# Adding the attention masks and the projection bias on VectorE in PSUM instead of with TensorE matmuls

## The edit

The masks are kept as one 128x256 bf16 tile; VectorE adds it in PSUM to the outer 256 columns of a head's scores (128 columns at the two ends of a sequence), waits until that is complete, and then takes the row maximum. The bias is spread over 128 partitions once, in the prologue (two matmuls and one VectorE copy); VectorE adds it while it moves the projection out of PSUM, and ScalarE only copies the swapped halves of qk inside SBUF. The two bias matmuls of a tile and up to 16 mask matmuls are gone. The diff, cut to its core:

```diff
-    c["mask0"] = np.where(jc >= i, 0.0, NEGM).astype(bf16)
-    c["mask2"] = np.where(jc <= i, 0.0, NEGM).astype(bf16)
+    c["mask"] = np.concatenate([np.where(jc >= i, 0.0, NEGM), np.where(jc <= i, 0.0, NEGM)],
+                               axis=1).astype(bf16)
...
+            e.wait_ge(Vbe, 1)
+            for nb in range(2):
+                mm = e.matmul(out=bank(2 + nb), lhsT=onesrowb[:],
+                              rhs=beff[0:1, nb * 512:(nb + 1) * 512], start=True, stop=True)
+            mm.then_inc(Tbe, 1)
...
                 for k in range(8):
-                    e.matmul(out=pS[half][:], lhsT=xn2T[:, k * 128:(k + 1) * 128],
-                             rhs=wqkv_sb[:, k, cols], start=(k == 0), stop=False)
-                mm = e.matmul(out=pS[half][:], lhsT=onesrowb[:], rhs=beff[0:1, cols],
-                              start=False, stop=True)
+                    mm = e.matmul(out=pS[half][:], lhsT=xn2T[:, k * 128:(k + 1) * 128],
+                                  rhs=wqkv_sb[:, k, cols], start=(k == 0), stop=(k == 7))
...
-                                  start=True, stop=(c == 1))
-                    if c == 0:
-                        mm = e.matmul(out=out[:, 0:128], lhsT=ident[:], rhs=tabs["mask0"][:],
-                                      start=False, stop=True)
-                    if c == 2:
-                        mm = e.matmul(out=out[:, 256:384], lhsT=ident[:], rhs=tabs["mask2"][:],
-                                      start=False, stop=True)
+                                  start=True, stop=True)
                 mm.then_inc(Tsim, 1)
...
-            def move_qk(t):
-                e.wait_ge(Tqk, t + 1)
-                src = by_head(pS[0][:])
-                dst = by_head(qk2[:])
-                e.copy(out=dst[:, :, 0:64], in_=src)
-                e.copy(out=dst[:, :, 64:96], in_=src[:, :, 32:64])
-                e.copy(out=dst[:, :, 96:128], in_=src[:, :, 0:32]).then_inc(Sqk, 1)
-
-            def move_v(t):
-                e.wait_ge(Tv, t + 1)
-                e.copy(out=by_head(vaug[t % 3][:])[:, :, 0:64], in_=by_head(pS[1][:])).then_inc(Sv, 1)
+            def swap_halves(t):
+                e.wait_ge(Vqk, t + 1)
+                heads = by_head(qk2[:])
+                e.copy(out=heads[:, :, 64:96], in_=heads[:, :, 32:64])
+                e.copy(out=heads[:, :, 96:128], in_=heads[:, :, 0:32]).then_inc(Sqk, 1)
...
-                if t + 1 < NT:
-                    move_qk(t + 1)
                 if tp >= 0:
                     move_attn(tp)
                 if t + 1 < NT:
-                    move_v(t + 1)
+                    swap_halves(t + 1)
 
...
+            e.wait_ge(Tbe, 9)
+            e.tensor_copy(out=bias[:], in_=pF[:, 1024:2048]).then_inc(Vbe, 1)
...
                 e.wait_ge(Tsim, i + 1)
                 if i >= 3:
                     e.wait_ge(Sx, i - 2)
+
+                if cs == [0, 1]:
+                    chained(e.tensor_tensor(out=pS[h % 2][:, 0:128], in0=pS[h % 2][:, 0:128],
+                                            in1=mask[:, 0:128], op=OP.add))
+                elif cs == [1, 2]:
+                    chained(e.tensor_tensor(out=pS[h % 2][:, 256:384], in0=pS[h % 2][:, 256:384],
+                                            in1=mask[:, 128:256], op=OP.add))
+                elif len(cs) == 3:
+                    outer = pS[h % 2][:].rearrange("p (w n) -> p w n", n=128)[:, 0:3:2, :]
+                    chained(e.tensor_tensor(out=outer, in0=outer,
+                                            in1=mask[:].rearrange("p (w n) -> p w n", n=128),
+                                            op=OP.add))
+                settle()
                 e.tensor_reduce(out=nmax[i % 3][:], in_=pS[h % 2][:, lo:hi], axis=AX.X, op=OP.max,
                                 negate=True).then_inc(Vmax, 1)
 
...
+            def take_qk(t):
+                if t == 0:
+                    e.wait_ge(Vbe, 2)
+                e.wait_ge(Tqk, t + 1)
+                e.tensor_tensor(out=by_head(qk2[:])[:, :, 0:64], in0=by_head(pS[0][:]),
+                                in1=by_head(bias[:, 0:512]), op=OP.add).then_inc(Vqk, 1)
+
+            def take_v(t):
+                e.wait_ge(Tv, t + 1)
+                e.tensor_tensor(out=by_head(vaug[t % 3][:])[:, :, 0:64], in0=by_head(pS[1][:]),
+                                in1=by_head(bias[:, 512:1024]), op=OP.add).then_inc(Vv, 1)
...
                     weigh(tp, 1)
+                if t + 1 < NT:
+                    take_qk(t + 1)
+                    take_v(t + 1)
+                if tp >= 0:
...
```

More of the change, by code:

```diff
@@ L118, in build_nc @@
         tabs = {k: sb("t_" + k, [128, 128], BF16)
-                for k in ("rq0", "rq1", "rq2", "rk", "mask0", "mask2")}
+                for k in ("rq0", "rq1", "rq2", "rk")}
+        mask = sb("mask_s", [128, 256], BF16)
+        bias = sb("bias_s", [128, D], F32)
         wmean = sb("wmean", [128, 8], F32)
@@ L192, in build_nc @@
         Th = S("Th"); Sh = S("Sh")
-        Tqk = S("Tqk"); Tv = S("Tv"); Sqk = S("Sqk"); Sv = S("Sv")
+        Tqk = S("Tqk"); Tv = S("Tv"); Vqk = S("Vqk"); Sqk = S("Sqk"); Vv = S("Vv")
         Tq = S("Tq"); Vq = S("Vq"); Vrot = S("Vrot")
@@ L198, in build_nc @@
         Tout = S("Tout"); Vy = S("Vy")
-        LDC_ALL = 16 * (len(tabs) + 6)
+        LDC_ALL = 16 * (len(tabs) + 7)
         mats = ((wgT, wg_sb), (wuT, wu_sb), (wdT, wd_sb))
@@ L237, in sync_engine @@
                 e.dma_start(out=tabs[k][:], in_=cap[k]).then_inc(LdC, 16)
+            e.dma_start(out=mask[:], in_=cap["mask"]).then_inc(LdC, 16)
             e.dma_start(out=ident[:], in_=cap["identb"]).then_inc(LdC, 16)
@@ L348, in project @@
                     if t:
-                        e.wait_ge(Sqk, t)
+                        e.wait_ge(Vqk, t)
                 elif t:
-                    e.wait_ge(Sv, t)
+                    e.wait_ge(Vv, t)
                 cols = slice(half * 512, (half + 1) * 512)
                 for k in range(8):
-                    e.matmul(out=pS[half][:], lhsT=xn2T[:, k * 128:(k + 1) * 128],
-                             rhs=wqkv_sb[:, k, cols], start=(k == 0), stop=False)
-                mm = e.matmul(out=pS[half][:], lhsT=onesrowb[:], rhs=beff[0:1, cols],
-                              start=False, stop=True)
+                    mm = e.matmul(out=pS[half][:], lhsT=xn2T[:, k * 128:(k + 1) * 128],
+                                  rhs=wqkv_sb[:, k, cols], start=(k == 0), stop=(k == 7))
                 mm.then_inc(Tv if half else Tqk, 1)
@@ L384, in scores @@
                     if tp + 1 < NT:
-                        e.wait_ge(Sqk, tp + 2)
+                        e.wait_ge(Vqk, tp + 2)
                 elif h == 1:
                     if tp + 1 < NT:
-                        e.wait_ge(Sv, tp + 2)
+                        e.wait_ge(Vv, tp + 2)
                 else:
@@ L458, in output @@
                 mm.then_inc(Tout, 1)
-            e.wait_ge(Vbe, 1)
             turn_xn(0)
@@ L575, in scalar_engine @@
             move_xn(0)
-            move_qk(0)
-            move_v(0)
+            swap_halves(0)
             move_xq(0)
@@ L833, in vector_engine @@
             quantise_x(0)
+            take_qk(0)
+            take_v(0)
             for t in range(NT + 1):
```

## The program it belongs to

```python
xn = (x - mu) * jax.lax.rsqrt(var + LN_EPS) * ln_g + ln_b
qkv = xn @ w_qkv.T                     # ln_b @ w_qkv.T is the projection bias
qk, v = jnp.split(qkv, 2, axis=-1)     # queries and keys share qk; 8 heads of 64
...
sim = jnp.einsum('bwie,bwje->bwij', bq, bk)      # 128 x 384 for each head and window
mask = (bq_k[:, None, :] - ws > b_t[:, :, None]) | (b_t[:, :, None] > bq_k[:, None, :] + ws) | pad_mask[:, None, :]
sim = jnp.where(mask[None], NEG, sim)
attn = jax.nn.softmax(sim, axis=-1)
out = jnp.einsum('bwij,bwje->bwie', attn, bv)
...
gate = jax.nn.silu(_bitlinear(x, w_gate)); up = _bitlinear(x, w_up)
return _bitlinear(gate * up, w_down)
```

## Baseline

| what | value |
|---|---|
| time, median of 3 runs | 3890.9 us (3890.86 to 3891.96) |
| the profiled execution's own time, its span | 3919.42 us, 3917.9 us |
| busy over the span: TensorE, VectorE, ScalarE | 91%, 58%, 42% |
| TensorE from 2000 to 2500 us, granted clock | 499.53 us busy of 500, 1.00 |
| VectorE and ScalarE from 2000 to 2500 us | 285.95 us and 233.24 us busy |
| one pass, between two starts of L313 | 2000.93 to 2056.04 |
| eight up matmuls, from the first start to the next group's | 2048.69 to 2050.42 |
| eight projection matmuls and their bias, the same | 2038.74 to 2040.88 |
| idle time of VectorE listed between 2018.80 and 2028.15 | none |
| from a row maximum's end to its exponential's start (head 1) | 2021.21 to 2021.35 |
| mean exponential of 128x384 from 2000 to 2600 us | 585 ns |

### Profiler output for the unedited kernel

One profiled execution on the slowest core, in us unless ns is written; L12 is line 12 of the kernel. 1 busy time (PEld: TensorE's weight loads), 2 busy tenths in 40 slices (PEclk: granted clock), 3 DMA queues, 4 the chain that ended last, 5 costly groups with the idle time before them and its releaser, 6 DMA issues.

```text
span 3917.9 us, 67339 instructions; the slowest of 8 cores (3886.0 to 3917.9 us)
## 1 busy us (share of the span) xinstructions
PE 3572.7 (91%) x23274; PEld 1852.5 (47%) x23340; DVE 2281.6 (58%) x3965; ACT 1654.7 (42%) x2753; POOL 0.2 (0%) x4
## 2 busy tenths in 40 slices
PE   1004999999999999999999999999999999999998
PEld 0002555555555555555555555555555555555454
DVE  5997655555555655565555655556555655556453
ACT  0001444444444444444444444444444444444343
POOL 0000000000000000000000000000000000000000
PEclk6557999999999999999999999999999999999889
DMA  7772000000000000000000000000000000000000
GB/s 239 248 244 75 17 33 33 32 18 33 33 33 17 33 33 33 30 20 33 33 33 22 29 33 33 33 17 33 33 33 23 28 33 33 33 17 33 33 12 23
DMA packets 39978, 180.72 MB, mean 46 GB/s; under 512 B 5091, under 2 KB 5092, under 8 KB 36836
## 3 DMA queue, kind: packets, MB, share of 16 engines
q1 hardware_dynamic: 39652, 176.41, 13.2%
HBM read 142.85 MB, written 33.55 MB: 45 GB/s over the span
## 4 chain that ended last, share of the span: by engine, by line
PE 91%; DVE 5%; issue 2%; DMA 2%; ACT 0%; SPq 0%; DVEq 0%; ACTq 0%
PE pF L376 23%; PE pF L440 23%; PE pF L368 23%; PE pS L354 6%; PE pF L455 3%; PE pT L333 3%; PE pT L409 2%; PE pS L393 2%; DVE stage L661 1%; DVE stage L664 1%; DVE wsums L643 1%; DMA stage<-wgT 1%; PE pF L423 1%; PE pS L356 1%; PE pT L313 1%
## 5 line engine op out<-in xcount | busy, mean ns | idle before, releaser
L440 PE MATMUL pF<-wd,hqT 128*128 128x512 fp8e4 x4096 | 995.9, 381 | 0.7 <-ACT hqT L532 0.7
L368 PE MATMUL pF<-wg,xqT 128*128 128x512 fp8e4 x4096 | 976.4, 382 | 1.4 <-ACT xqT L526 1.4
L376 PE MATMUL pF<-wu,xqT 128*128 128x512 fp8e4 x4096 | 976.4, 382 | 0.0
L761 DVE SCALAR_TENSOR_TENSOR h_sb<-pF,xst,gsb 128x512 f32<-128x512 f32 x512 | 384.4, 751 | 588.4 <-PE pF L376 588.3
L376 PEld LDWEIGHTS pF<-wu,xqT 128*128 128x128 bf16 x4096 | 392.3, 98 | 429.4 <-issue 23.2
L532 ACT ACTIVATE hqT<-pT,decode 128x512 bf16<-128x512 int16 x512 | 351.6, 687 | 545.8 <-PE pT L333 545.7
L368 PEld LDWEIGHTS pF<-wg,xqT 128*128 128x128 bf16 x4096 | 381.4, 98 | 370.4 <-issue 21.4
L590 ACT ACTIVATE gsb<-pF,xst 128x512 f32<-128x512 f32 x512 | 351.9, 687 | 483.0 <-PE pF L368 482.3
L440 PEld LDWEIGHTS pF<-wd,hqT 128*128 128x128 bf16 x4096 | 369.9, 98 | 337.3 <-issue 15.9
L565 ACT COPY expT<-pT 128x384 bf16<-128x384 bf16 (+1 forms) x512 | 241.9, 472 | 431.5 <-PE pF L423 383.6
L800 DVE TENSOR_REDUCE nmax<-pS 128x1 f32<-128x384 f32 (+1 forms) x512 | 277.6, 542 | 122.1 <-PE pS L401 107.1
(11 more groups left out here) (86 smaller groups left out, 2930.0 us busy)
## 6 DMA issues: line engine op xcount, KB each, us to landing
xb<-x SPq DMA_DIRECT2D x64, 512.0 KB, 5.0
xr<-x SPq DMA_DIRECT2D x64, 512.0 KB, 4.2
y<-xr SPq DMA_DIRECT2D x64, 512.0 KB, 2.8
stage<-wgT SPq DMA_DIRECT2D x11, 2048.0 KB, 23.4
stage<-wuT SPq DMA_DIRECT2D x11, 2048.0 KB, 10.9
stage<-wdT SPq DMA_DIRECT2D x11, 2048.0 KB, 11.3
stage<-wqkvT SPq DMA_DIRECT2D x2, 2048.0 KB, 13.8
stage<-woutT SPq DMA_DIRECT2D x1, 2048.0 KB, 24.0
```

The costliest lines, as they stand in the source:

```text
L368: mm = e.matmul(out=bank(2 * n + 2), lhsT=xqT[t % 2][:, k * 128:(k + 1) * 128], rhs=wg_sb[:, k, n * 512:(n + 1) * 512], start=(k == 0), st ...
L376: mm = e.matmul(out=bank(2 * n + 3), lhsT=xqT[t % 2][:, k * 128:(k + 1) * 128], rhs=wu_sb[:, k, n * 512:(n + 1) * 512], start=(k == 0), st ...
L440: e.matmul(out=bank(nb), lhsT=hqT[:, k * 128:(k + 1) * 128], rhs=wd_sb[:, k, nb * 512:(nb + 1) * 512], start=(k == 0), stop=False)
L761: e.scalar_tensor_tensor(out=h_sb[:, n * 512:(n + 1) * 512], in0=bank(2 * n + 3), scalar=xst[t % 3][:, 26:27], in1=g_sb[n % 2][:], op0=OP. ...
```

## Timing with the edit

About level: a run takes 0.3% more time than it did.

| what | before | after |
|---|---|---|
| time, median | 3892.0 us | 3903.8 us |
| ratio of after to before | | 1.003, 95% interval 1.002 to 1.004 |
| the profiled execution's own time, its span | 3919.42, 3917.9 us | 3904.95, 3903.4 us |
| busy over the span: TensorE, VectorE, ScalarE | 91%, 58%, 42% | 90%, 66%, 41% |
| one pass, mean of over 50 passes on core 0 | 55.06 us | 55.26 us |

The account below looks back on a forecast made before the run. TensorE was taken to bound every pass; head 7's scores about 1.4 us late, less 0.1 and 0.8 us saved, made about +0.4 us a pass, +25 us over 62 tiles, plus one or two; forecast 3912 us, range 3865 to 3945.

Parts of the forecast that it names:

- TensorE bounds the kernel, and removals shorten the pass: Every pass: TensorE busy 499.53 of 500 us; work leaving it shortens the pass unless another engine then holds it up.
- A pair of mask matmuls is worth 0.11 us of TensorE a head: Attention scores: a mask matmul takes 0.06 us start to start; 16 masks are 0.9 us a pass, the last pair 0.1.
- VectorE has room on average, but not here: VectorE runs without a gap from the last chunk's product to head 5's row maximum and statistics, 2018.80 to 2028.15 us.
- The size of an add: Each head's mask add on VectorE costs 0.59 us; heads 1 to 5 push head 5's maximum back by 2.9 us.
- The slack of 1.45 us: Between head 5's maximum and head 7's scores, sharing a bank: 1.45 us spare, so these scores come about 1.4 us later.
- The sum: Whole pass: late scores against the last mask pair (0.1 us) and biases (0.8 us) saved; about 0.4 us longer, +25 us.
- spreading the bias in the prologue: Prologue: broadcasting the bias adds one or two us to the kernel.
- The other side: Mask adds of 0.35 us, 0.45 with wait, or larger slack: near 3870 us; chance of over 0.2% faster 0.22.
- Its other case: Attention stage: with no wait at all on VectorE, the kernel ends near 3785 us.

## Afterwards

### Why the prediction was right

**The cause of the outcome.** TensorE lost about 1.7 us of work in each pass of 55 us and then waited 2.0 us more, so that a pass grew by 0.2 to 0.3 us. Each mask add delays a head's row maximum, which VectorE takes; the exponential waits for the maximum, and the scores two heads later wait for the exponential, whose PSUM bank they need; and VectorE had no gap in that stretch to take the adds up. Runs show it: moving the masks alone to VectorE took 3955.5 us against 3892.8 us, moving the bias alone took 3841.4 us, and the whole change with only the order of VectorE's instructions altered took 3805.8 us against the 3903.8 us of the change as made.

**TensorE bounds the kernel, and removals shorten the pass.** Right. With the bias alone moved, TensorE is busy 500.00 of 500 us and a pass is 0.85 us shorter; I had 0.82 us for two bias matmuls.

**A pair of mask matmuls is worth 0.11 us of TensorE a head.** Right where nothing waits: from head 0 to head 1 the step fell from 2.00 to 1.89 us, and from head 7 to the last values from 6.23 to 6.12 us.

**VectorE has room on average, but not here.** Right, and the step that decided. It was busy 57% of the time in mid-kernel, yet without a gap from the product of the last chunk to the statistics behind head 5's maximum. From the start of that product (2024.21) to the end of head 5's maximum (2035.93) it now takes 11.72 us, against 8.91 before: 2.81 us more for five adds. I had 2.95 us.

**The size of an add.** Somewhat too large: I put 0.59 us for the add and the wait for its end, from the listed 0.48 us of an operation with the same 256 columns in PSUM and two tensor inputs, plus about 0.1 us. The add took 0.427 us and the next start came 0.53 us after its own; that makes 2.65 of the 2.81 us. Of the rest, 0.11 us is one step in the scale of h, where the last reciprocal started 0.41 us after the operation ahead of it and 0.30 us before. The Trainium skill (VectorE: DVE Perf Modes, "The TRN2 errata — SBUF-src ops pay a fixed extra latency per instruction") gives (N + 151) / 0.96 ns for an fp32 tensor_tensor add of N elements, checked there at 512 and 2048, which makes an estimate of 424 ns for 256. The 427 ns of this trace agree, although the data here sit in PSUM and one input is bf16.

**The slack of 1.45 us.** The forecast held that head 5's maximum could end 1.45 us later before head 7's scores, which use the same bank, came late. Right: these scores now start 0.87 us after the end of head 5's maximum (2035.93 to 2036.80), and before there were 2.33 us between the two, which leaves 1.46 us. The chain itself starts 0.11 us earlier. So the delay is 2.81 - 0.11 - 1.46 = 1.24 us, and the trace shows 14.75 us from head 0's scores to head 7's against 13.51 before. I had forecast 1.4 us.

**The sum.** Right in sign and near in size: +0.4 us a pass was forecast. In the pass read here it is 1.24 us of delay less 0.11 for the last mask pair and 0.86 for the biases, +0.27 us, and over all passes, with the lighter ones at the ends of sequences, +0.19 us, so 12 us instead of the 20 us of the forecast's 3912. The terms were less near than the last line. As stated (five adds of 0.59 us, less 0.1 and the slack of 1.45, less 0.1 for the last mask pair and 0.8 for the biases) they make 0.45 to 0.5 us more a pass and 3920 us or somewhat above; the text rounded this to +0.4 us and +25 us, which makes about 3917, and then forecast 3912. No reason is given for either step, and that both went the right way is luck: the terms missed by 16 us or more, the forecast by 8. What the terms had too much is 0.16 us of delay, by the size of an add, and the bias, worth 0.86 instead of 0.82 us. One or two us were added for spreading the bias in the prologue; none showed: the first tile's transposes start 1.4 us earlier than before on core 0.

**The other side.** The forecast's strongest way to be wrong was an add of 0.35 us, 0.45 us with its wait, for 3870 us (its own 0.7 against 0.9 us saved would make some 3879). The add, 0.43 and 0.53 us with its wait, lies a little over half-way between that and what I took. Its other case, no wait on VectorE at all, was put at 3785 us; the kernel without the adds took 3798.3 us and did not reach it: head 1's exponential holds head 3's scores for 0.22 us even then, of which 0.18 us come from the wait ahead of the maximum, which that run kept.

### What to carry to other kernels

Work taken off the bounding engine is worth its time only if what replaces it stays off the chain that feeds that engine; a busy share of 57% says nothing on that. Look in the stretch for an engine without gaps, add the new work instruction by instruction, and set it against the slack between its last result and the instruction that needs it. If the sum is negative, look at the order first: here independent work (a quantisation, the statistics of a later tile) stood ahead of results that TensorE was waiting for, and moving it behind them was worth 98 us, eight times the size of the measured loss, and made the change 2.2% faster than the kernel before (3805.8 us).

### What the runs showed of the hardware that was not expected

The bias matmul, one row by 128 against 512 columns, cost nearly twice what its columns do. An ordinary 512-column matmul starts 0.216 us after the one before it (eight in 1.73 us), and a pass lost 0.86 us with two bias matmuls, 0.43 us each. Before, the weight loads of the bias had 0.42 us of idle time each ahead of them, listed as issue (7.6 us for 18, from 2000 to 2500 us). The Trainium skill (TensorEngine Tiling (Array Packing), Key Properties) says that a change of tiling mode drains TensorE. Whether a one-row operand among 128-row ones is such a change no run here shows.

The wait between an add and the maximum behind it has its own price. An independent VectorE operation starts 0.08 us before the listed end of the one ahead (2030.98 + 0.56 against 2031.46), and a dependent one 0.10 us after it (2030.45 + 0.43 against 2030.98). That is 0.18 us for the dependence, a third of the 0.53 us that an add costs. The same pair of operations shows it too, the second statistics operation and head 5's maximum. In the kernel before the maximum does not wait for the statistics:

```profile
2026.58 0.68 DVE L675 BATCH_NORM_STATS2 xst<-xb 128x6 f32<-128x512 f32 x1
2027.17 0.54 DVE L800 TENSOR_REDUCE nmax<-pS 128x1 f32<-128x384 f32 x1
```

In the kernel with the adds taken out again but their wait kept, it does:

```profile
2035.96 0.68 DVE L667 BATCH_NORM_STATS2 xst<-xb 128x6 f32<-128x512 f32 x1
2036.75 0.56 DVE L793 TENSOR_REDUCE nmax<-pS 128x1 f32<-128x384 f32 x1
```

From start to start it is 0.59 us without the wait and 0.79 us with it. The Trainium skill (VectorE: DVE Perf Modes, The DRAIN you can't avoid) reports that a semaphore after each of eight copies cost nothing extra over one after the last. In this case the pair with the wait is 0.20 us wider, and the measurement decides for these operations.
